# Cross attention of a decoder layer: head sums merged ahead of the division, value bias folded into the output bias, key tiles of consecutive rows

### What is the reference?

```python
x = x + self_attention(layernorm(x))
Q, K, V = proj(layernorm(x), Wq, bq), proj(ctx, Wk, bk), proj(ctx, Wv, bv)   # (32, 16, 56 or 1500, 8)
scores = einsum('bhqd,bhkd->bhqk', Q, K) / sqrt(8)
scores = where(mask == 0, -1e9, scores)
x = x + merge_heads(softmax(scores) @ V) @ Wo.T + bo
x = x + layernorm(gelu(layernorm(x) @ W_fc_ternary.T)) @ W_proj_ternary.T
```

### What was edited?

Four things change.

- `ctx_v` now gives partition p of tile t the key 125 t + p, so a tile holds consecutive keys. Each 512-byte row is then a piece of its own in the transfer (1500 for each batch, 125 before), and the mask is read without a stride.
- The two heads' sums of a pair are merged on their way out of PSUM: two VectorE operations make `own` in place of one copy to `raw`. One denominator matmul over `own` replaces two over `raw`, and one multiplication by the reciprocal replaces two scaled ones and two adds of the value bias.
- The value bias passes once through `woT` and is added to the output bias during self attention.
- TensorE's load of the flag `calm` into a register moves from the end of tile 8's work to right behind the values matmuls of that tile.

```diff
-        ctx_v = ctx.rearrange("b (p t) d -> b p t d", t=KT)
+        ctx_v = ctx.rearrange("b (t p) d -> b p t d", t=KT)
...
+                if a == 1:
+                    pool.wait_ge(bo_ready, 1)
...
+                    if half == 1 and u == 0:
+
+                        pe.wait_ge(bv_ready, 1)
+                        for a in range(2):
+                            last = nc.tensor.matmul(bank1[0][3][0:TOK, 2 * D:3 * D], bv_w[:, a, :], woT[:, a, :],
+                                                    start=(a == 0), stop=(a == 1))
+                        last.then_inc(bv_done, 1)
...
+                if half == 1:
+                    pe.wait_ge(bo_ready, 1)
...
-                for h in range(2):
-                    last = nc.tensor.matmul(psM[:, 0:GQ].rearrange("p (a q) -> p a q", a=2), sel_den[:, h, :],
-                                            raw[:, :, h, :], start=(h == 0), stop=(h == 1))
-                last.then_inc(den_done, 1)
+                nc.tensor.matmul(psM[:, 0:GQ], sel_den[:, 0, :], own[:, :, :].rearrange("p a q -> p (a q)"),
+                                 start=True, stop=True).then_inc(den_done, 1)
...
+                    if t == FLAG_AT and s.has(1):
+
+                        pe.wait_ge(calm_ready, b + 2)
+                        pe.reg_load(pe_calm, calm[0:1, bass.ds(b + 1, 1)])
...
-                    if t == FLAG_AT and s.has(1):
-
-                        pe.wait_ge(calm_ready, b + 2)
-                        pe.reg_load(pe_calm, calm[0:1, bass.ds(b + 1, 1)])
...
+                for h in range(2):
+                    last = nc.vector.tensor_scalar(sel_den[:, h, :], blk_f[:, :], bits_f[:, 1:2], den_row[:, h:h + 1],
+                                                   ALU.is_equal, ALU.mult)
+                link(last)
+
+                link(nc.vector.tensor_tensor(sel_den[:, 1, :], sel_den[:, 1, :], sel_den[:, 0, :], ALU.subtract))
+                link(nc.vector.tensor_tensor(sel_den[:, 1, :], sel_den[:, 1, :], odd_f[:, :], ALU.mult))
+                link(nc.vector.tensor_tensor(sel_den[:, 0, :], sel_den[:, 0, :], sel_den[:, 1, :], ALU.add))
+                for a in range(2):
+                    last = nc.vector.tensor_scalar(bv_w[:, a, :], ones[:, 0:TOK], bv_c[:, a:a + 1], None, ALU.mult)
+                last.then_inc(bv_ready, 1)
...
+                    dve.wait_ge(bv_done, 1)
+                    nc.vector.tensor_tensor(bo_r[:, :], bank1[0][3][0:TOK, 2 * D:3 * D], bo_r[:, :], ALU.add
+                                            ).then_inc(bo_ready, 1)
...
-                nc.vector.tensor_copy(raw[:, :, :, :].rearrange("p a h q -> p (a h q)"), psV[:, 0:2 * GQ]
-                                      ).then_inc(raw_ready, 1)
+                parts = psV[:, 0:2 * GQ].rearrange("p (a h q) -> p a h q", a=2, h=2)
+                nc.vector.tensor_scalar(even[:, :, :], parts[:, :, 0, :], head_of[:, 0:1], None, ALU.mult
+                                        ).then_inc(rec_c, 1)
+                dve.wait_ge(rec_c, 2 * s.b - 1)
+                nc.vector.scalar_tensor_tensor(own[:, :, :], parts[:, :, 1, :], head_of[:, 1:2], even[:, :, :],
+                                               ALU.mult, ALU.add).then_inc(raw_ready, 1)
 
             def divided(s):
 
                 dve.wait_ge(den_done, s.b)
                 nc.vector.reciprocal(rec[:, :, :].rearrange("p a q -> p (a q)"), psM[:, 0:GQ]).then_inc(rec_c, 1)
-                dve.wait_ge(rec_c, 2 * s.b - 1)
-                nc.vector.scalar_tensor_tensor(o_0[:, :, :], raw[:, :, 0, :], head_of[:, 2:3], rec[:, :, :],
-                                               ALU.mult, ALU.mult)
-                nc.vector.scalar_tensor_tensor(o_1[:, :, :], raw[:, :, 1, :], head_of[:, 3:4], rec[:, :, :],
-                                               ALU.mult, ALU.mult).then_inc(rec_c, 1)
                 dve.wait_ge(rec_c, 2 * s.b)
 
                 at_least(dve, y2_done, s.half(-1))
-                for a in range(2):
-                    last = nc.vector.scalar_tensor_tensor(oT[:, a, s.par(-1) * S:(s.par(-1) + 1) * S], o_0[:, a, :],
-                                                          bv_c[:, a:a + 1], o_1[:, a, :], ALU.add, ALU.add)
-                last.then_inc(o_ready, 1)
+                nc.vector.tensor_tensor(oT[:, :, s.par(-1) * S:(s.par(-1) + 1) * S], own[:, :, :], rec[:, :, :],
+                                        ALU.mult).then_inc(o_ready, 1)
...
-                nc.vector.tensor_scalar(m01[CROW:ROWS, :].rearrange("q (t p) -> q t p", t=KT),
-                                        mask_in[CROW:ROWS, :].rearrange("q (p t) -> q t p", t=KT), 0.0, 0.0,
-                                        ALU.is_equal, ALU.add, accum_out=masked[CROW:ROWS, :]).then_inc(mask_used, 1)
+                nc.vector.tensor_scalar(m01[CROW:ROWS, :], mask_in[CROW:ROWS, :], 0.0, 0.0, ALU.is_equal,
+                                        ALU.add, accum_out=masked[CROW:ROWS, :]).then_inc(mask_used, 1)
```

More of the change, by code:

```diff
@@ L114, in decoder_layer @@
         part_f = sb("part_f", [128, 1])
-        bits_i = sb("bits_i", [128, 5], I32)
-        bits_f = sb("bits_f", [128, 5])
+        bits_i = sb("bits_i", [128, 4], I32)
+        bits_f = sb("bits_f", [128, 4])
         col_i = sb("col_i", [128, 128], I32)
@@ L125, in decoder_layer @@
         cmask = sb("cmask", [TOK, TOK])
-        head_of = sb("head_of", [128, 4])
-        den_row = sb("den_row", [128, 1])
+        head_of = sb("head_of", [128, 2])
+        den_row = sb("den_row", [128, 2])
         sel_den = sb("sel_den", [128, 2, 128])
+        bv_w = sb("bv_w", [D, 2, TOK])
         qcol_i = sb("qcol_i", [128, G, 2, S], I32)
@@ L198, in decoder_layer @@
         nmaxT = sb("nmaxT", [G, GQ], BF16)
-        raw = sb("raw", [D, 2, 2, S])
+        even = sb("even", [D, 2, S])
+        own = sb("own", [D, 2, S])
         rec = sb("rec", [D, 2, S])
-        o_0 = sb("o_0", [D, 2, S])
-        o_1 = sb("o_1", [D, 2, S])
         oT = sb("oT", [D, 2, 2 * S])
@@ L252, in decoder_layer @@
         y1_done, x2_ready = sem("y1_done"), sem("x2_ready")
+        bv_ready, bv_done, bo_ready = sem("bv_ready"), sem("bv_done"), sem("bo_ready")
         qT_done, qT_ready = sem("qT_done"), sem("qT_ready")
@@ L970, in head_constants @@
                 nc.vector.tensor_scalar(bits_i[:, 0:1], part_i[:, :], 3, 1, ALU.logical_shift_right, ALU.bitwise_and)
-                nc.vector.tensor_scalar(bits_i[:, 4:5], part_i[:, :], 3, None, ALU.logical_shift_right)
+                nc.vector.tensor_scalar(bits_i[:, 3:4], part_i[:, :], 3, None, ALU.logical_shift_right)
                 nc.vector.tensor_scalar(bits_i[:, 1:2], part_i[:, :], 5, None, ALU.logical_shift_right)
                 nc.vector.tensor_scalar(bits_i[:, 2:3], part_i[:, :], 31, None, ALU.bitwise_and)
-                nc.vector.tensor_scalar(bits_i[:, 3:4], part_i[:, :], 3, 3, ALU.logical_shift_right, ALU.bitwise_and)
                 nc.vector.tensor_scalar(odd_i[:, :], col_i[:, :], 3, 1, ALU.logical_shift_right, ALU.bitwise_and)
@@ L979, in head_constants @@
                 link(nc.vector.tensor_copy(blk_f[:, :], blk_i[:, :]))
-                nc.vector.tensor_scalar(head_cols[:, :], col_f[:, 0:H], bits_f[:, 4:5], None, ALU.is_equal)
+                nc.vector.tensor_scalar(head_cols[:, :], col_f[:, 0:H], bits_f[:, 3:4], None, ALU.is_equal)
                 nc.vector.tensor_scalar(head_of[:, 0:1], bits_f[:, 0:1], 0.0, None, ALU.is_equal)
                 nc.vector.tensor_scalar(head_of[:, 1:2], bits_f[:, 0:1], 1.0, None, ALU.is_equal)
[L985 to L993, removed]
+                nc.vector.tensor_scalar(den_row[:, 0:1], bits_f[:, 2:3], float(GR), None, ALU.is_equal)
+                link(nc.vector.tensor_scalar(den_row[:, 1:2], bits_f[:, 2:3], float(GR + DK), None, ALU.is_equal))
+                for h in range(2):
[8 more added lines that the diff above has]
+                last.then_inc(bv_ready, 1)
             def stack_constants():
```

### What does the profiler show before the change?

One profiled execution on the slowest core, in us unless ns is written; L12 is line 12 of the kernel. 1 busy time (PEld: TensorE's weight loads), 2 busy tenths in 40 slices (PEclk: granted clock), 3 DMA queues, 4 the chain that ended last, 5 costly groups with the idle time before them and its releaser, 6 DMA issues.

```text
span 784.6 us, 28695 instructions
## 1 busy us (share of the span) xinstructions
PE 721.7 (92%) x11338; PEld 558.4 (71%) x11339; DVE 605.2 (77%) x1265; ACT 517.9 (66%) x734; POOL 219.1 (28%) x278
## 2 busy tenths in 40 slices
PE   3886789999999999999999999999999999988867
PEld 1654567777777777777777777777777777777546
DVE  6677789887878787878788878787878888864554
ACT  1343447677777777777777777777777777757687
POOL 4101333333333333333333333333333333330000
PEclk9767789999999999999999999999999999989999
DMA  7102876778787777787777777777777778650001
GB/s 163 34 0 75 197 178 154 185 188 193 180 188 180 189 176 188 175 188 176 189 175 189 175 190 181 185 185 184 184 185 185 184 185 186 149 138 3 1 13 35
DMA packets 62725, 119.81 MB, mean 153 GB/s; under 512 B 31264, under 2 KB 36288, under 8 KB 62688
## 3 DMA queue, kind: packets, MB, share of 16 engines
q1 hardware_dynamic: 62688, 119.29, 64.4%
HBM read 90.11 MB, written 29.16 MB: 152 GB/s over the span
## 4 chain that ended last, share of the span: by engine, by line
PE 60%; DVE 23%; issue 8%; ACT 6%; POOL 1%; DMA 1%; DVEq 0%; SPq 0%; ACTq 0%; POOLq 0%
PE psV L733 17%; PE psS L808 16%; PE psA L719 9%; DVE khl L1254 6%; PE psA L697 5%; DVE rec L1169 3%; DVE kmax L1141 3%; PE psA L705 2%; DVE qe L1224 2%; DVE qhl L1231 2%; ACT probs L543 2%; PE psM L831 2%; ACT hT L579 1%; PE psM L762 1%; ACT khl L558 1%
## 5 line engine op out<-in xcount | busy, mean ns | idle before, releaser
L543 ACT ACTIVATE probs<-psS 125x896 f32<-125x896 f32 x384 | 349.3, 920 | 187.5 <-PE psS L808 180.7
L464 POOL COPY stack<-mb 57x750 int32<-57x750 int32 x256 | 202.6, 843 | 421.7 <-DVE mb L1213 421.7
L808 PE MATMUL psS<-qs,stack 121*128 121x112 bf16 x3072 | 213.1, 214 | 8.5 <-issue 4.2
L808 PEld LDWEIGHTS psS<-qs,stack 121*128 121x128 bf16 x3072 | 168.1, 99 | 44.8 <-issue 37.3
L733 PE MATMUL psV<-probs,vt 125*32 125x112 f32 x6144 | 187.8, 263 | 0.2 <-ACT probs L543 0.2
L733 PEld LDWEIGHTS psV<-probs,vt 125*32 125x32 f32 x6144 | 141.3, 110 | 60.2 <-issue 33.9
L719 PE MATMUL psA<-wvT,ctxT 128*125 128x128 f32 x768 | 108.4, 286 | 10.6 <-DVE khl L1254 10.6
L1200 DVE TENSOR_SCALAR_CACHE_REDUCE m<-mask_in 57x1500 bf16<-57x1500 int32 x32 | 91.0, 2844 | 28.4 <-issue 28.4
L705 PE MATMUL psA<-ctxT,wkT 128*128 128x500 f32 x192 | 102.8, 619 | 3.5 <-DVE khl L1254 3.4
L719 PEld LDWEIGHTS psA<-wvT,ctxT 128*125 128x125 f32 x768 | 93.5, 192 | 16.1 <-DVE khl L1254 16.1
L1265 DVE COPY vt<-psA 125x512 f32<-125x512 f32 x96 | 63.3, 684 | 15.6 <-PE psA L719 15.2
(11 more groups left out here) (194 smaller groups left out, 602.7 us busy)
## 6 DMA issues: line engine op xcount, KB each, us to landing
stack<-khl_scratch SPq DMA_DIRECT2D x64, 750.0 KB, 8.3
khl_scratch<-khl SPq DMA_DIRECT2D x32, 750.0 KB, 3.6
cin<-in_ctx_dram SPq DMA_DIRECT2D x32, 672.0 KB
mask_in<-in_mask_BxSxS_ik_dram SPq DMA_DIRECT2D x32, 281.2 KB
qhl_scratch<-qhl SPq DMA_DIRECT2D x32, 112.0 KB, 3.7
qs<-qhl_scratch SPq DMA_DIRECT2D x64, 56.0 KB, 2.0
cin<-in_ctx_dram SPq DMA_DIRECT2D x32, 78.0 KB
mask_in<-in_mask_BxSxS_ik_dram SPq DMA_DIRECT2D x32, 46.9 KB
```

The lines of the kernel that those rows point to most:

```text
L464: nc.gpsimd.tensor_copy(stack[CROW:ROWS, s.par(1), g * S2:(g + 1) * S2].bitcast(I32), mb[CROW:ROWS, :].bitcast(I32)).then_inc(rep_done, 1)
L543: nc.scalar.activation(probs[:, t % 4, :].rearrange("p (h n) -> p h n", h=2), psS[0:KP, 2 * (t % 2):2 * (t % 2) + 2, 0:G * GQ // 2], ACT.E ...
L808: last = nc.tensor.matmul(psS[:, 2 * (t % 2) + g // 4, (g % 4) * GQ:(g % 4 + 1) * GQ], keys_of(s.u, g, t), qs[0:ROWS, s.u, g, :], start=Tr ...
```

### How fast was the old version?

| what | value |
|---|---|
| median of the runs | 780.67 us |
| profiled execution, its own time | 786.68 us |
| its span | 784.6 us |
| TensorE busy (matmul) | 721.7 us, 92% |
| VectorE busy | 605.2 us, 77% |
| ScalarE busy | 517.9 us, 66% |
| GpSimd busy | 219.1 us, 28% |
| granted TensorE clock, mean | 0.963 |
| DMA queue q1 | 62688 packets, 119.29 MB, 64.4% of 16 engines |
| key stack load, 750.0 KB, issue to landing | 8.3 us |

### Faster or slower?

The edit saved 2.6% of the run time.

The changed kernel takes 762.68 us (median of 10 runs, 754.78 to 768.57) against 780.27 us (10 runs, 777.4 to 789.61). The ratio is 0.9744 with a 95% interval of 0.9701 to 0.9787: faster by 2.1 to 3.0%. The ratios of this document compare the means of the fast runs (here 760.56 and 780.53 us, without one run of each kernel over 1.5% above its fastest), and so differ a little from the ratio of the medians. The profiled execution took 761.89 us with a span of 759.9 us, at a mean granted clock of 0.968.

The account below looks back on a forecast made before the run. The prediction took the cross-attention steps to be bound by TensorE, with a small wait for VectorE in each. Its sum was 780.7 - 8 (denominators) - 9 (wait) + 2 (transfers) = 766 us, range 756 to 779.

Parts of the forecast that it names:

- the wait that the shorter division removes: Values matmul waiting for VectorE in cross attention, 0.35 us a step; 0.3 us should go, 9 us in all.
- the denominators: TensorE from the denominators' first weight load to the next scores, 0.74 us; half the passes save 0.25 us a step, 8 us.
- the transfers: Context loads in 512-byte pieces: some 5.3 us of the queue per batch, now about 3; 2 us allowed on the path.
- The wait that takes up the mask's saved time: VectorE waiting for TensorE ahead of qz, 26.6 us over 29 steps, said to absorb the mask's saving.
- The shortening itself: VectorE from the reciprocal to the key operation, 1.87 us: one multiplication replaces four operations, about 0.65 us less.
- The mask: VectorE's mask operation of 2848 ns falls by about a microsecond without the stride, worth nothing on the path.
- The strongest case for slower: Small pieces cost twice as much, the DMA queue bounds, steps wait 0.6 us more, about 800 us; slower had chance 0.09.
- The flag load: TensorE's moved load of the flag has no visible gap in front of it: zero gain.
- The bias: The value bias, folded into the output bias, costs under 1 us once.

### Why was the prediction right, and which of its terms were not?

The prediction said 766 us with a range of 756 to 779 and a chance of 0.8 for faster; the kernel took 762.68 us against 780.27. The direction was right, and so was the main mechanism, the wait that the shorter division removes. Three of its terms were mis-sized: that wait was worth more, the denominators and the transfers less. So the sum came near the measured time in part by luck, as these errors partly cancel. The wait that takes up the mask's saved time was also named wrongly.

**The main cause.** The steps of cross attention last as long as TensorE's work and its few waits. In each step the second values matmul, on TensorE, waited for VectorE, which sat on the division of the last batch before it read the key projection out of the buffer that this matmul needs. From the reciprocal to the key operation VectorE now takes 1.06 to 1.16 us where it took 1.87 to 1.97, and the wait is gone: 13.7 us of weight-load idle in 27 steps before, 0.0 after. With the merged sums, the short division and the folded bias alone, the other parts undone, this wait was 0.0 as well, the later steps took 19.21 us against 19.77, and the kernel 771.62 us beside 781.38. With everything but the short division, four operations put back, the wait returned (10.6 us in 28 steps), the step was 19.44 us against 19.02 in the changed kernel, and the kernel took 773.52 us beside 783.26.

**The size of that wait.** The prediction took 0.35 us a step of this wait, of which 0.3 should go, 9 us in all. It read the idle time from the matmul rows. The weight-load rows of the same instructions had 0.51 us. With four operations of the division put back the step grew by 0.42 us, and with the merge and the short division as the main part left it was 0.56 us under that of the kernel before, so 13 to 18 us over 32 steps. By their run times the same two kernels say 10 to 13 us. The shortening itself, forecast as about 0.65 us, was 0.8 us. The Trainium skill, "Perfetto Trace Analysis", section "Tensor Engine Instruction (MATMUL, LD_WEIGHTS)", says that the profiler estimates the end of a matmul from its size and does not observe it. The traces agree: in one step of the run with the long division put back the matmul and its first weight load both start at 441.92 us, yet the matmul row has 0.19 us of idle time ahead of it and the weight-load row 0.35, as the modelled end of the matmuls ahead lies later than that of their weight loads.

**The denominators.** The prediction took 0.25 us in each step for half the passes, 8 us. It was right about the place: from the first weight load to the next scores 0.74 us became 0.51. It was wrong to put all of it on the path. With the matmul issued twice in the changed kernel the step grew by 0.10 us and not by 0.22 (767.27 us against 762.68, with intervals that overlap). Right behind it stands the third key matmul, which also needs VectorE's first key operation, and that one comes at the end of the chain that prepares the queries. In one step of the changed kernel VectorE ends that operation at 411.18 us and the third key matmul starts at 411.29. So about 3 us of the 8 came, and as 0.10 us is only twice what these means can't tell, that size is rough.

**The mask.** That the shorter mask is worth nothing on the path holds within 0.1 us a step. VectorE's mask operation fell from 2848 to 1712 ns, 36 us in 32 steps. The wait that took this up was not the one the prediction named, ahead of qz, the first operation on the next queries, which got shorter (26.6 us over 29 operations, then 18.7). It was the one ahead of the merge of the sums, where VectorE waits for TensorE's weighted values: 31.4 us over 28 steps, where the copy before had idled 2.8 over 27. With layout and mask as before, all else changed, the merge idled 2.8 us and the kernel took 764.53 us.

**The transfers.** The price was too high: 2.3 us more of the queue for each batch was forecast from the load of x, whose 6.3 us are from issue to landing and not the engines' own time, and the shares of the queue give 0.9 us (28 us in 32 batches). Of the 2 us allowed for it on the path nothing is seen in the steps: with the same mask, the step is 19.05 us with 512-byte pieces and 19.10 with 6144-byte ones. The Trainium skill, "DMA: Bandwidth & Descriptors", section "Specifications", gives 512 bytes as the smallest transfer at line rate. The trace is near that and no more: 12 times the pieces, same bytes, 0.9 us more engine time for each batch. The strongest case for slower, a queue that becomes the bound at about 800 us, did not come: its engines stood at 0.85 busy in the steps, after 0.78.

**The flag load.** Zero was right: put back, the kernel took 763.31 us. **The bias** cost no time that is seen: the first qz starts at 83.4 us where it was 84.6.

**The sum.** 9 + 8 - 2 = 15 us were forecast and 17.6 measured between the medians. The steps of the two traces make more of it, 0.76 x 32 = 24 us: 13 to 18 from the wait, 3 from the denominators and up to 2.6 from mask and layout (0.08 us a step), near what such means resolve. The profiled execution of the kernel before was 6.4 us above its median, and where the other executions were faster no trace shows.

### What carries over to other kernels?

Ask which operations stand between a shared engine's last input and the output that the bound engine waits for, and shorten those: 0.8 us of VectorE there was worth 0.4 to 0.56 us a step, while 1.1 us of the same engine in front of an idle stretch was worth about 0.1 or less. Read the wait of a matmul from its weight-load row, and before all the passes saved are counted as gain, look at what the matmul behind them waits for. A transfer cut into 512-byte pieces can cost nothing while the queue has room, but what room is left should be looked at.

### What did the runs show beyond that?

**VectorE and GpSimd hold each other up.** The two small query operations on VectorE (128 x 56, one for each head) run while GpSimd copies the mask. The first of them takes 0.25 us or more, by where it falls among the copies. Two steps of the kernel with layout and mask as before, timelines of GpSimd and of VectorE in narrow windows, so that each row is one operation:

```profile
446.54 0.82 POOL L467 COPY stack<-mb 57x750 int32<-57x750 int32 x1
465.44 0.82 POOL L467 COPY stack<-mb 57x750 int32<-57x750 int32 x1
```

```profile
446.42 0.25 DVE L1239 TENSOR_SCALAR qe<-qz,head_of 128x56 f32<-128x56 f32 x1
...
465.46 0.85 DVE L1239 TENSOR_SCALAR qe<-qz,head_of 128x56 f32<-128x56 f32 x1
```

The copies follow each other at about 0.76 us around these operations. The operation that starts 0.12 us ahead of a copy takes 0.25 us, the one that starts 0.02 us behind the start of a copy takes 0.85, until 0.11 us after the next copy has started (466.20). In the changed kernel the same holds with values between: one that starts at 407.39 us, 0.51 us ahead of the next copy, takes 0.63. The Trainium skill, "SBUF — State Buffer", section "Who interferes with whom", describes an exclusive lock: a VectorE operation in a two-port mode and a GpSimd operation block each other for a whole instruction, and one with two inputs in SBUF contends with a GpSimd operation that reads SBUF. The trace agrees in that the long operation ends right behind the copy that was running (466.31 us, with the copy's end at 466.26); in which mode the operation runs, no row shows.

This is how the length of the mask operation can reach TensorE: it moves the copies, they stretch the query operation or not, and the third key matmul waits more or less. The kernel with the strided mask on the new layout has both cases in one trace:

```profile
276.13 0.25 DVE L1239 TENSOR_SCALAR qe<-qz,head_of 128x56 f32<-128x56 f32 x1
...
279.83 0.30 PEld L717 LDWEIGHTS psA<-ctxT,wkT 128*128 128x128 f32 x2
...
313.90 0.82 DVE L1239 TENSOR_SCALAR qe<-qz,head_of 128x56 f32<-128x56 f32 x1
...
318.00 0.30 PEld L717 LDWEIGHTS psA<-ctxT,wkT 128*128 128x128 f32 x2 [0.35 <-issue]
```

With the short operation the third key matmul comes 3.70 us behind it and the step, from one qz to the next, takes 18.73 us (275.88 to 294.61). With the long one it comes 4.10 us behind and the step takes 19.18 (313.65 to 332.83). So a single step can lose 0.4 us by this. No run moved the copies alone.

**The reserve of the query transfer was smaller in this execution.** In the profiled execution of the kernel after, the store of the queries to DRAM takes 8.0 us to landing, where it took 3.7 (median of 32; DMA issues of the kernel after):

```profile
stack<-khl_scratch SPq DMA_DIRECT2D x64, 750.0 KB, 9.4
...
qhl_scratch<-qhl SPq DMA_DIRECT2D x32, 112.0 KB, 8.0
```

Their load then starts at 399.87 us in a step whose first scores run inside the group from 400.94 us on. Before, the load started at 409.10 us for scores from 415.76 us on. One wait of 0.4 us for it is left in the trace from 100 to 640 us. The small pieces alone do not make it so: the other four kernels with them landed the store in 3.8 to 4.5 us, among them the one that differs by the place of the flag load alone (4.2). What made the difference stays open.
